# Masked attentions: the mask added by VectorE on the way from PSUM to SBUF, instead of by matmuls on TensorE

### What is the reference?

```python
# attention 1 (mask 1x1x64x64)
scores = jnp.einsum('bhqd,bhkd->bhqk', qh, kh) * scale
scores = jnp.where(mask == 0, jnp.float32(-1000000000.0), scores)
probs = jax.nn.softmax(scores, axis=-1)
attn = jnp.einsum('bhqk,bhkd->bhqd', probs, vh)
...
# attention 2 (mask 128x64)
keep = (mask != 0)[:, None, None, :]
scores = jnp.where(keep, scores, NEG)
attn = jax.nn.softmax(scores, axis=-1)
```

### What does the change do?

The mask tile becomes f32 and lies once over the 128 partitions of a score tile (query rows of two sequences), instead of twice for the two halves. TensorE writes the scores alone. VectorE adds the mask while it moves psS to sc, and then takes maximum and difference from sc, the difference in place. TensorE may refill psS after the add (semaphore s_add) in the masked attentions.

```diff
--- before.py
+++ after.py
@@ -124,8 +124,8 @@
         mhalf = sb("mhalf", [P, LT])
         eps = sb("eps", [P, LT])
         eps1 = sb("eps1", [P, LT])
-        m_int = sb("m_int", [P, 2, LT, SEQ], I32)
-        negm = sb("negm", [P, 2, 2, LT, SEQ], BF16)
+        m_int = sb("m_int", [P, LT, SEQ], I32)
+        negm = sb("negm", [P, 2, LT, SEQ])
         ident16 = sb("ident16", [P, P], BF16)
         b1 = sb("b1", [P, 16])
         b2 = sb("b2", [E, D])
@@ -182,7 +182,7 @@
         q_ps, q_ev, rope1, kt_ok, v_ok = map(sem, ("q_ps", "q_ev", "rope1", "kt_ok", "v_ok"))
         s_ps, s_max, s_sub, p_ok, t_ps, pt_ok, pv_ps, rd_ok, at_sb = map(
             sem, ("s_ps", "s_max", "s_sub", "p_ok", "t_ps", "pt_ok", "pv_ps", "rd_ok", "at_sb"))
-        s_go, ln_d = map(sem, ("s_go", "ln_d"))
+        s_go, ln_d, s_add = map(sem, ("s_go", "ln_d", "s_add"))
         bv_ok, gb_ps, gb_ok, x_b, y_ps, x_up = map(sem, ("bv_ok", "gb_ps", "gb_ok", "x_b", "y_ps", "x_up"))
         m_ok = sem("m_ok")
         FF = {}
@@ -205,7 +205,7 @@
         q8_ok, q16_ok, f_ps, f16_ok, fb_ok, x_f = map(sem, ("q8_ok", "q16_ok", "f_ps", "f16_ok", "fb_ok", "x_f"))
 
 
-        CREDITED = [pt_ok, s_sub, t_ps, pv_ps, at_sb, y_ps, x_up, s_ps,
+        CREDITED = [pt_ok, s_sub, s_add, t_ps, pv_ps, at_sb, y_ps, x_up, s_ps,
                     f_ps, f16_ok, fb_ok, q16_ok, x_f]
         for n in FF:
             CREDITED += [FF[n][k] for k in ("dn_ps", "g_done", "act_ok", "up_ps")]
@@ -274,7 +274,7 @@
             load(tcon[:, :], a["tcon"].broadcast_to([P, 32 + NB + E * E]))
             load(tg[:, :], a["gates"].broadcast_to([P, 8]))
             for b in range(2):
-                load(m_int[b * SEQ:(b + 1) * SEQ, 0, 0, :], a["mask_qk"])
+                load(m_int[b * SEQ:(b + 1) * SEQ, 0, :], a["mask_qk"])
             assert nconst[0] == N_CONST
             sp.wait_ge(init, N_INIT)
 
@@ -314,7 +314,7 @@
                     sp.wait_ge(m_ok, val(i, u, 1, 1))
                     for b in range(2):
                         src = a["mask_bk"][:, b, at, :]
-                        sp.dma_start(m_int[:, b, :, :], src.broadcast_to([P, LT, SEQ])).then_inc(mask_in, 16)
+                        sp.dma_start(m_int[b * SEQ:(b + 1) * SEQ, :, :], src.broadcast_to([SEQ, LT, SEQ])).then_inc(mask_in, 16)
 
 
 
@@ -936,25 +936,16 @@
                     e.wait_ge(kexp_in, val(i, u, 16 * H, 16 * H * (lay * NK + 1)))
                     e.wait_ge(q_ev, val(i, u, QUSES[lay], qbase(lay) + QUSES[lay]))
 
-                e.wait_ge(s_sub, val(i, u, LT, K0 + lay * NS + s))
-                masked = lay in (1, 2)
-                if masked:
-
-                    if s == 0:
-                        e.wait_ge(m_ok, 1 if lay == 1 else val(i, u, 1, 2))
+                if lay in (1, 2):
+                    e.wait_ge(s_add, val(i, u, LT, K0 + (lay - 1) * NS + s))
+                else:
+                    e.wait_ge(s_sub, val(i, u, LT, K0 + lay * NS + s))
                 e.sem_inc(s_go, 1)
-                if masked:
-                    for half in range(2):
-                        for k in range(2):
-                            rows_ = slice(64 * k, 64 * k + 64)
-                            m = negm[rows_, 0, 0, 0:1, :] if lay == 1 else negm[rows_, b, half, s:s + 1, :]
-                            e.matmul(psS[64 * half:64 * half + 64, 512 * k:512 * k + 512], ident16[rows_, rows_],
-                                     m.broadcast_to([64, PAIRS, SEQ]), start=True, stop=False)
                 for half in range(2):
                     for k in range(2):
                         c = s * P + half * SEQ
                         m = e.matmul(psS[64 * half:64 * half + 64, 512 * k:512 * k + 512], qT[64 * k:64 * k + 64, b, c:c + SEQ],
-                                     kexp[64 * k:64 * k + 64, b, :, c:c + SEQ], start=not masked, stop=True)
+                                     kexp[64 * k:64 * k + 64, b, :, c:c + SEQ], start=True, stop=True)
                 m.then_inc(s_ps, 1)
 
             def p_turn(lay, i, u, s):
@@ -1273,7 +1264,7 @@
 
             e.tensor_copy(ident16[:, :], ident[:, :])
             e.tensor_copy(tri16[:, :], tri[:, :])
-            e.tensor_scalar(negm[:, 0, 0, 0, :], m_int[:, 0, 0, :], 0.0, -NEG, ALU.is_equal, ALU.mult).then_inc(m_ok, 1)
+            e.tensor_scalar(negm[:, 0, 0, :], m_int[:, 0, :], 0.0, -NEG, ALU.is_equal, ALU.mult).then_inc(m_ok, 1)
 
 
             w, big, half, full = (wqs[:, k, :] for k in range(4))
@@ -1330,6 +1321,13 @@
 
                 e.wait_ge(t_ps, val(i, u, LT, K0 + lay * NT + s - 1))
                 src = v3(psS[:, :], H)
+                if lay in (1, 2):
+                    if lay == 2 and s == 0:
+                        e.wait_ge(m_ok, val(i, u, 1, 2))
+                    m = negm[:, 0, 0:1, :] if lay == 1 else negm[:, u % 2, s:s + 1, :]
+                    e.tensor_tensor(sc[:, s % 2], src, m.broadcast_to([P, H, SEQ]), ALU.add).then_inc(s_add, 1)
+                    e.wait_ge(s_add, val(i, u, LT, K0 + (lay - 1) * NS + s + 1))
+                    src = sc[:, s % 2]
                 e.tensor_reduce(mx[:, :], src, AX, ALU.max).then_inc(s_max, 1)
                 e.wait_ge(s_max, n)
                 e.tensor_tensor(sc[:, s % 2], src, over_keys(mx[:, :]), ALU.subtract).then_inc(s_sub, 1)
@@ -1349,7 +1347,7 @@
             def masks(i, u):
 
                 e.wait_ge(mask_in, val(i, u, 32, 32))
-                e.tensor_scalar(negm[:, u % 2], m_int[:, :, :, :], 0.0, -NEG, ALU.is_equal, ALU.mult).then_inc(m_ok, 1)
+                e.tensor_scalar(negm[:, u % 2], m_int[:, :, :], 0.0, -NEG, ALU.is_equal, ALU.mult).then_inc(m_ok, 1)
 
             def combine(lay, u):
```

### What did one profiled run look like?

How to read it: one execution, slowest core, us unless ns; L and a number is a source line. 1 busy time by engine, 2 the same in 40 slices (tenths; PEclk the granted TensorE clock), 3 DMA queues, 4 the chain that set the end, 5 groups by cost and what they waited for, 6 DMA issues and landing times. The chain is left out here.

```text
span 3576.9 us, 74617 instructions
## 1 busy us (share of the span) xinstructions
PE 2541.9 (71%) x28328; PEld 1817.7 (51%) x28328; DVE 1496.7 (42%) x3771; ACT 1387.9 (39%) x1967; POOL 1016.0 (28%) x1117
## 2 busy tenths in 40 slices
PE   5888745288885898899999699825999221887700
PEld 2555434177773555577777355512555220777700
DVE  3555544322223787311111477675677442000022
ACT  3555423122222565444454366502666100444300
POOL 4444446511114554100000000011111465111176
PEclk9999966599997999999999899956999555999955
DMA  3110100155552221000000111100111001555422
GB/s 81 24 23 21 23 25 37 65 159 163 163 165 87 53 53 47 14 0 0 0 0 0 42 44 43 39 0 23 30 29 30 27 37 65 170 166 179 157 69 72
DMA packets 136656, 216.95 MB, mean 61 GB/s; under 512 B 28313, under 2 KB 83617, under 8 KB 136226
## 3 DMA queue, kind: packets, MB, share of 16 engines
q1 hardware_dynamic: 112914, 162.07, 16.1%
q0 software_dynamic: 23296, 52.47, 4.4%
q10 hardware_dynamic: 272, 0.13, 0.0%
HBM read 153.61 MB, written 42.07 MB: 55 GB/s over the span
## 5 line engine op out<-in xcount | busy, mean ns | idle before, releaser
L1333 DVE TENSOR_REDUCE mx<-psS 128x16 f32<-128x1024 f32 x264 | 322.5, 1221 | 297.3 <-PE psS L956 295.5
L702 ACT ACTIVATE work<-psT 128x1024 f32<-128x1024 f32 x260 | 266.4, 1025 | 190.9 <-PE psT L965 181.9
L696 ACT ACTIVATE work<-work 128x1024 f32<-128x1024 f32 x264 | 278.5, 1055 | 156.4 <-DVE work L1335 152.8
L443 POOL TENSOR_TENSOR ve<-mv,eps 128x4 f32<-128x4 f32 x102 | 20.2, 199 | 1103.1 <-DVE mv L1309 1101.0
L1335 DVE TENSOR_TENSOR work<-psS,mx 128x1024 f32<-128x1024 f32 x264 | 323.3, 1225 | 9.0
L965 PEld LDWEIGHTS psT<-ident,work 128*128 128x128 f32 x2080 | 233.9, 142 | 156.1 <-issue 86.7
L956 PE MATMUL psS<-kexp,qT 64*64 64x512 f32 x2112 | 292.7, 623 | 27.7 <-DMA kexp<-kT 15.7
L562 POOL DMA_INDIRECT xg<-gio,posi x256 | 251.1, 981 | 177.1 <-DVE gts L1506 98.1
L596 POOL DMA_DIRECT2D yg<-ysb x144 | 102.8, 714 | 671.9 <-DVE ysb L1639 339.1
L493 POOL DMA_INDIRECT gio<-yg,posi x256 | 261.6, 1022 | 84.6 <-issue 76.4
L965 PE MATMUL psT<-ident,work 128*128 128x128 f32 x2080 | 280.4, 278 | 4.5 <-ACT work L702 3.3
(11 more groups left out here) (224 smaller groups left out, 4658.4 us busy)
## 6 DMA issues: line engine op xcount, KB each, us to landing
w_ffn<-in_wmoe SPq DMA_DIRECT2D x72, 578.0 KB, 3.8
w_ffn<-in_wmoe SPq DMA_DIRECT2D x72, 576.0 KB, 4.1
ctxT<-in_ctxT SPq DMA_DIRECT2D x76, 256.0 KB, 2.7
kexp<-kT SPq DMA_DIRECT2D x1152, 16.0 KB
xin<-xg SPq DMA_DIRECT2D x144, 128.0 KB, 3.4
yg<-ysb POOLq DMA_DIRECT2D x144, 128.0 KB, 3.6
m_int<-in_mask_bk SPq DMA_DIRECT2D x36, 128.0 KB, 3.0
xg<-gio,posi POOLq DMA_INDIRECT x256, 2.3
```

Source lines behind the costliest of these rows:

```text
L696: e.activation(sc[:, s % 2], sc[:, s % 2], ACT.Exp).then_inc(p_ok, 1)
L702: e.activation(pT[:, s % 2, :], psT[:, :], ACT.Copy).then_inc(pt_ok, 1)
L1333: e.tensor_reduce(mx[:, :], src, AX, ALU.max).then_inc(s_max, 1)
```

### What were the times without the change?

| | before |
|---|---|
| median of 3 runs | 3569.53 us |
| profiled execution, its own time | 3578.69 us |
| its span | 3576.9 us |
| PE busy | 2541.9 us (71%) |
| DVE busy | 1496.7 us (42%) |
| ACT busy | 1387.9 us (39%) |
| POOL busy | 1016.0 us (28%) |
| attention 1, 1160 to 1420 us: PE, DVE, ACT busy in 260 us | 232.95, 196.86, 156.36 us |
| attention 2, 2040 to 2280 us: PE, DVE, ACT busy in 240 us | 226.98, 172.48, 153.94 us |

### What happened to the run time?

New time over old: 1.0312, so slower.

The change made the kernel slower: 3681.28 us, the median of 8 runs (3675.18 to 3687.75), against 3569.95 us for the kernel before (8 runs, 3563.01 to 3575.57). The ratio is 1.0312, 95% interval 1.0298 to 1.0325, or 111 us. The profiled execution took 3678.84 us; that of before was 9 us above its median, so the two traces differ by 100 us only.

What follows compares the result with a forecast made beforehand. With three passes VectorE was to set the pace nearly alone. Attention 1 at 0.88 and attention 2 at 0.56 us a step longer gave 66 x 1.44 = 95 us; 3662 us was predicted, range 3630 to 3700.

Steps and rivals of the forecast that it cites:

- the added pass takes 1.23 us: VectorE in attentions 1 and 2: a third pass over 128x1024 takes 1.23 us, 1.25 us with its gap.
- maximum and difference gain nothing from SBUF: VectorE's score passes, 1.22 and 1.23 us from psS; the forecast expected no gain for add or difference from SBUF.
- the way to a faster kernel: Maximum and difference over SBUF at twice the rate, three passes about 2.5 us, kernel near 3520 us; faster given 4%.
- make most of VectorE's waits for scores vanish: Attentions 1 and 2: 0.41 us off TensorE and psS freed earlier remove most waits, 0.37 and 0.69 us a step.
- VectorE and TensorE bounded the two stages together: Attentions 1 and 2 before the change: both engines bound them, at about 5 and 4.7 us a step, little to spare.
- goes on waiting 2.27 us for the reciprocal: Once a chunk the normalisation waits 2.27 us, as ScalarE makes the reciprocal only behind the last difference's exponential.
- attention 1 gets 58 us longer: Attention 1: 1.25 - 0.37 = 0.88 us a step longer, over 66 score steps.
- attention 2 gets 37 us longer: Attention 2: 1.25 - 0.69 = 0.56 us a step longer, over 66 score steps.
- the longer softmax chain: Masked attentions: the forecast said only that it does not shorten the normalisation's wait, and gave it no time.
- the clock counts as nothing: The clock, like the halved mask load, was counted as nothing in the forecast.

### Why was the prediction right, and where its terms were off?

The main cause is the third VectorE pass over 128x1024 in each of 132 steps, 1.22 us a pass. With this pass added alone and the mask matmuls kept, the kernel took 3679.0 us, 1.0313 times the time before; the change made it 1.0312 times. Part of the loss comes with the pass wherever it lies: put behind the difference, where no one waits for it, it took 61 us over a kernel without masks. The rest is its place ahead of maximum, difference and exponential: with psS released after the difference in both, the kernel with the pass ahead took 90 us more (3710.6 against 3621.0 us). The earlier release of psS pays 29 us of these back. From the 122 us that this makes over the kernel without masks go the 8 us by which that kernel was faster than the one before, which leaves the 111 us measured, within the spread of the medians.

- That the added pass takes 1.23 us, and that maximum and difference gain nothing from SBUF: right, 1.22, 1.22 and 1.225 us in the trace after. The row it was read from, an add over 512 columns in 0.69 us, has a 16-bit input and so was weaker ground than the passes after. The Trainium skill, page "VectorE: DVE Perf Modes", section "The perf-mode tier table (the rule you actually need)", has the fp32 add of two tensors and the reduction at the single rate from SBUF as from PSUM. The trace agrees with these numbers, and the way to a faster kernel, by which SBUF would double the rate of maximum and difference, fell. Its price of 3520 us did not follow from its own terms either: the waits saved, 66 x (0.37 + 0.69) = 70 us, less the 7 us for a little longer passes, give some 3506 us.
- That TensorE without the mask matmuls and with psS free earlier would make most of VectorE's waits for scores vanish, 0.37 us a step in attention 1 and 0.69 us in attention 2, 70 us in all: 47 us of these waits went. The forecast had no split between the two causes. The runs have: without any masks the kernel was 8 us faster than before, though 54 us of matmuls were gone, and with three VectorE passes having the matmuls or not made no difference outside the noise. The early release is worth 29 us. Even without it the two attentions grew by only 136 us for 161 us of passes (70.0 and 65.7 us, read as in the result), so the passes also fill idle time that VectorE had.
- That VectorE and TensorE bounded the two stages together, with little to spare on either: not shown. VectorE was busy 72% of the time in attention 2, and TensorE's relief was worth almost nothing.
- That the normalisation, once a chunk, goes on waiting 2.27 us for the reciprocal: right, 2.34 us a time in attention 2 in both traces. It stays because the pass lies ahead of the difference; behind it, it shrank to 1.4 us.
- That attention 1 gets 58 us longer: it got 48. The waits for scores went as forecast, by 24.1 us over the whole attention where 66 x 0.37 = 24.4 us were counted. The trace of before has two long waits of the normalisation, 11.5 us together, with a releaser the profile calls only remote, and the one after has none; they are some 7 us longer than two usual ones. VectorE's busy time grew by 78 us where 66 x 1.25 = 82.5 us were counted. The two together account for the 10 us.
- That attention 2 gets 37 us longer, since its waits for scores go away: the term was too small, it got 57. This is the step that was mis-sized. Of these waits 22.6 us went over the whole attention and not 66 x 0.69 = 45.5 us, and up to 5.8 us at a time stayed. The difference comes later in the step, ScalarE serves its queue in order with the exponential ahead of the copy of the values, TensorE waits for that copy (26.3 us in 10 waits between 2080 and 2300 us) and is then granted part of the lower clock, and the scores two steps on come late. With the copy put ahead of the exponential no wait for scores was left between 2080 and 2300 us, attention 2 took 346.5 us and the kernel 3650.7 us. The kernel before gains from the same swap too (attention 2 303.6 us), so with the swap in both attention 2 grew by 43 us, against the 37: the queueing explains 14 of the 20 us, and 6 us stay open. The forecast had nothing for the longer softmax chain in its sum, and that was wrong for this reason.
- That the clock counts as nothing: not quite. It fell from 0.99 to 0.95 over attention 2 and from 0.98 to 0.93 over attention 1, and TensorE was busy 3 us less where 54 us of matmuls were taken off. Between 2080 and 2300 us it was 1.00 before, 0.96 after and 1.00 again with the swap, so there it followed from the wait for the copy. In attention 1 it didn't come back with the swap. No run changes the clock alone, so what it cost in time is not shown.

The terms of the forecast add up to 95 us, 3664.6 us, and 3662 us was stated; 105 us are in the two attentions of the traces, and 111 us in the medians. The two errors, +20 us in attention 2 and -10 us in attention 1, half cancel, so that the total came so near is partly luck.

Open: what sets the pace of the masked attentions before the change, as neither VectorE nor TensorE is filled without the mask matmuls (153 and 197 us busy of 220). Open in part: why the swap on ScalarE didn't shorten attention 1, which took 390.0 us with it and 383.8 us without, in one trace each. The trace with the swap shows another wait in its place: TensorE waited 27.3 us instead of 13.7 us between 1160 and 1420 us for VectorE's normalised x, its granted clock there was 0.88 instead of 0.94, and the normalisation then waited up to 2.9 us for an output projection. No run takes this apart.

### What carries over to other kernels?

Moving work from the busiest engine by busy share to the next one pays only if the second has idle time in that stage which nothing else claims; TensorE was 95% busy in attention 2 and VectorE 72%, and still the 0.41 us a step taken off the one were worth 8 us in all, and nothing measurable beside the third pass, while 1.22 us on the other cost 0.8 us a step. Count what the receiving engine waits for, and ask which of these waits the moved work fills and which it pushes back. A pass ahead of the point where another engine's in-order queue goes on can cost twice: its time, and what stands behind it in that queue. Putting independent work of that queue ahead of the late piece took 24 us off attention 2 here; in attention 1 another wait took the place of the one removed, so look which comes next.

### What did the runs show of the hardware beyond the question?

GpSimd's gathers take longer in the runs in which VectorE has a pass with two inputs in SBUF. The groups of these gathers between 1160 and 1420 us, first after, then without masks but with a pass over two SBUF tiles, then without masks and without that pass:

```profile
L493 POOL DMA_INDIRECT gio<-yg,posi x89 | 106.6, 1198 | 25.7 <-issue 25.7
```

```profile
L494 POOL DMA_INDIRECT gio<-yg,posi x91 | 108.3, 1190 | 26.3 <-issue 26.3
```

```profile
L493 POOL DMA_INDIRECT gio<-yg,posi x96 | 98.4, 1025 | 27.7 <-issue 27.7
```

Against 1024 ns before, the mean is 1198 ns after. The timeline after, VectorE and GpSimd, shows one case each:

```profile
1242.41 1.22 DVE L1333 TENSOR_TENSOR work<-work,mx 128x1024 f32<-128x1024 f32 x1
...
1244.58 1.22 DVE L1328 TENSOR_TENSOR work<-psS,negm 128x1024 f32<-128x1024 f32 x1
```

```profile
1242.79 1.76 POOL L493 DMA_INDIRECT gio<-yg,posi  x1 [0.30 <-issue]
1244.85 1.01 POOL L493 DMA_INDIRECT gio<-yg,posi  x1 [0.30 <-issue]
```

The gather that begins at 1242.79, within the difference over two SBUF tiles (`work` and mx), takes 1.76 us; the one at 1244.85, next to the add that reads psS, takes 1.01 us. Before, the difference read psS. The Trainium skill, page "GPSIMD Engine Reference", section "Specifications", says that GpSimd shares its SBUF interfaces with VectorE and that VectorE instructions with two SBUF inputs contend with it. The trace agrees, 1.76 against 1.01 us. GpSimd was busy 134 of these 260 us in both traces; what the slower gathers cost in time, if anything, no run shows.
